# Where a GNN kernel forms its sums: column sums in ScalarE's lifts, the skip addition on VectorE, and the order of one VectorE step

**Profiler page.** The page is one execution under the profiler, slowest core; times in us unless marked ns, Lnnn a source line. Parts: engine busy times, 40 slices in busy tenths (PEclk is TensorE's granted clock), DMA queues, the critical chain, the costliest instruction groups (busy, mean ns, idle before and its releaser), DMA issues. The chain is left out here.

```text
span 13362.6 us, 184949 instructions
## 1 busy us (share of the span) xinstructions
PE 8693.3 (65%) x49289; PEld 6642.5 (50%) x49289; DVE 9108.5 (68%) x29960; ACT 6493.5 (49%) x15432; POOL 7112.5 (53%) x6481
## 2 busy tenths in 40 slices
PE   5663046666667778999999978556644656565830
PEld 5663036656665556777777755334422334333410
DVE  7885248878886557777777756466666878687930
ACT  4442025544555666666666656444444544353333
POOL 7775776646660003233322245477476757575757
PEclk9987567877888999999999999888877888797755
DMA  5653245545446873444444444333255656465632
GB/s 177 190 184 107 86 138 162 164 136 164 161 161 192 263 256 136 153 154 156 155 154 153 148 134 146 102 98 104 83 178 162 182 148 184 142 184 146 184 106 81
DMA packets 1073916, 2042.83 MB, mean 153 GB/s; under 512 B 179271, under 2 KB 338343, under 8 KB 1069183
## 3 DMA queue, kind: packets, MB, share of 16 engines
q1 hardware_dynamic: 891148, 1679.54, 38.0%
q0 software_dynamic: 175680, 347.00, 10.3%
q10 hardware_dynamic: 6066, 4.48, 0.1%
HBM read 1063.76 MB, written 982.31 MB: 153 GB/s over the span
## 5 line engine op out<-in xcount | busy, mean ns | idle before, releaser
L2555 POOL DMA_INDIRECT grows<-gat_tab,new_i x1568 | 1705.3, 1088 | 828.9 <-issue 505.8
L1567 POOL TENSOR_TENSOR res<-y,norm_rows 128x512 f32<-128x512 f32 x196 | 248.5, 1268 | 1605.1 <-ACT y L1759 1605.1
L2060 POOL DMA_INDIRECT grows<-tab_y,new_i x784 | 754.6, 963 | 525.5 <-issue 219.8
L2655 PE MATMUL pair<-turn_w,h_b 128*128 128x130 f32 x3144 | 507.5, 311 | 656.7 <-DVE h_b L2834 581.9
L1801 DVE SCALAR_TENSOR_TENSOR hl<-wt 128x512 f32<-128x512 f32 x588 | 524.8, 893 | 585.1 <-ACT wt L1735 585.1
L1759 ACT ACTIVATE y<-uo,mvs 128x128 f32<-128x128 f32 x1568 | 646.9, 485 | 551.6 <-DVE mvs L1869 551.5
L444 POOL TENSOR_TENSOR acc_p<-acc_p,s_out 128x512 f32<-128x512 f32 x392 | 593.1, 1513 | 522.8 <-DVE s_out L847 516.8
L1567 POOL TENSOR_TENSOR res<-yin,norm_rows 128x512 f32<-128x512 f32 x196 | 332.6, 1697 | 999.9 <-DMA yin<-tab_y 997.0
L565 PE MATMUL bank<-sage_r,s_ht 128*128 128x128 f32 x4704 | 688.0, 293 | 249.6 <-DVE s_out L847 123.4
L575 PE MATMUL bank<-ident,s_y 128*128 128x128 f32 x1179 | 271.7, 372 | 887.9 <-ACT s_y L669 886.5
L2655 PEld LDWEIGHTS pair<-turn_w,h_b 128*128 128x128 f32 x3144 | 436.3, 214 | 732.8 <-DVE h_b L2834 636.2
(11 more groups left out here) (501 smaller groups left out, 30477.4 us busy)
## 6 DMA issues: line engine op xcount, KB each, us to landing
gat_tab<-rows_o SPq DMA_DIRECT2D x776, 260.0 KB, 2.6
gat_tab<-eo SPq DMA_DIRECT2D x392, 260.0 KB, 2.7
spare<-gat_tab SPq DMA_DIRECT2D x392, 260.0 KB, 3.6
sage_tab<-s_out SPq DMA_DIRECT2D x388, 256.0 KB
spare<-own_x SPq DMA_DIRECT2D x294, 256.0 KB
zin<-sage_tab SPq DMA_DIRECT2D x146, 512.0 KB, 4.4
tab_y<-sk_yo SPq DMA_DIRECT2D x146, 512.0 KB, 6.9
tab_y<-y SPq DMA_DIRECT2D x194, 260.0 KB, 2.3
```

The costliest lines, as they stand in the source:

```text
L1567: pool.tensor_tensor(res[k][:, q % RES[k]], a, bc(b, GT), ALU.add).then_inc(d_res[k].h, 1)
L2060: pool.indirect_dma_start(out=arow[:, c % ring, :], out_offset=None, in_=src_tab[:, :], in_offset=bass.IndirectOffsetOnAxis(ap=new_i[:, c: ...
L2555: pool.indirect_dma_start(out=grows[:, c % ring, :], out_offset=None, in_=tab[:, :], in_offset=bass.IndirectOffsetOnAxis(ap=new_i[:, c:c + ...
L2655: mm = pe.matmul(pair[0][:, at:at + W], h_b[:, b % 4, j * D:(j + 1) * D], turn_w[:, L, :], start=True, stop=True)
```

**Timings so far.**

| stage (us from the start) | what its rows show |
|---|---|
| the whole profiled execution | 13364.99 us, span 13362.6 us |
| SAGE layer 0, `s_out` written 48.5 to 1108.2 | GpSimd (POOL) 157 of 200 us busy, 141 to 143 instructions in 200 us; VectorE (DVE) 167 to 176 of 200 |
| batch norm 0, to 1797 | POOL scatters, 144 to 155 of 200 us busy |
| SAGE layers 1 and 2, 1800.1 to 4037.5 (with batch norm 1 between) | DVE 160 to 166 of 200 us busy, PE 135 to 139, granted TensorE clock 0.80; one beat 10.96 us |
| skip pass, 4136.9 to 5024.1 | PE 154 to 155 of 200 us busy, clock 1.00; DMA share 0.82 to 0.85, 260 to 263 GB/s; one unit 6.01 us |
| dense chain, 5041.7 to 7676.0 | PE 187 to 188 of 200 us busy, clock 1.00; 13.5 us for each of 196 slots |
| GAT edge layers and output, to the end | not touched by the diff |

**Computes.**

```python
# N = 100000 nodes, D = 128, E = 50000 edges sorted by dst; three layers of this:
def _sage_bn_relu(x, src, dst, Wl, Wr, b, gamma, beta):
    agg = jax.ops.segment_sum(x[src], dst, num_segments=N)
    deg = jax.ops.segment_sum(jnp.ones_like(dst, dtype=x.dtype), dst, num_segments=N)
    mean_nbr = agg / jnp.maximum(deg, 1.0)[:, None]
    h = mean_nbr @ Wl + x @ Wr + b
    mu, var = jnp.mean(h, axis=0), jnp.var(h, axis=0)
    return jax.nn.relu(gamma * (h - mu) * jax.lax.rsqrt(var + EPS) + beta)
...
x = _layernorm(x + _L0_gnn_ref(x, ...))                                   # three SAGE layers, then the skip
x = _layernorm(x + relu(x @ W_self.T + b_self + (neigh_mean @ W_neigh.T + b_neigh)))
x = _layernorm(x + (x @ WS_w.T + WS_b + h_agg))                           # attention over neighbours
x = _layernorm(x + _L3_gnn_ref(x, ...))                                   # five GAT layers, leaky_relu between
```

**Modification.**

- SAGE layers, dense part: GpSimd's running sum `acc_p` (layers 1 and 2) and VectorE's additions of `s_out` to `acc_s` (layer 0) are gone. ScalarE's lift of the transposed rows, which feeds the product, also writes its own sum over the nodes (`accum_out`) to `x_sum`, one column per group.
- SAGE layers, edge part: in layers 0 and 1 VectorE adds the neighbour means `s_y`, before the product, to `acc_s` (`count_y`), where it added the product's result and, in layer 0, subtracted `s_zg`. Layer 2 keeps the former addition. `s_y` is scaled by `inv_last`, which is zero for slots that aren't the last of their node.
- `batch_norm` turns these sums of inputs into the sum of outputs by one or two products with the layer's weights, between two more handovers from VectorE to TensorE.
- Skip pass: TensorE no longer adds `xin` through an identity product; VectorE adds it as it copies the group from PSUM to `ub` in SBUF (`add_x`). Statistics and normalisation read `ub`, TensorE waits for `k_add` before it reuses a PSUM bank, and ScalarE's `norm` no longer waits for VectorE's `norm` of the same group.
- Dense chain: `residual(n - 11, OUT)`, which empties `bank[3]`, stands ahead of `leak(n - 10, 3)` on VectorE.

```diff
                 def _(pool):
-                    def total_d(q):
-                        m = parts(q // 2)
-                        pool.wait_ge(d_row.h, d_row.at(q + 1))
-                        if q >= 1:
-                            pool.wait_ge(d_summed.h, d_summed.at(q))
-                        pool.tensor_tensor(acc_p[0:m], acc_p[0:m], outd[0:m, q % DR, :, 0:D], ALU.add).then_inc(d_summed.h, 1)
...
                     def lift_d(q):
...
-                        lift_bn(s_ht[:, q % 2, :], T_D[:, :], first).then_inc(d_lifted.h, 1)
+                        m = parts(q // 2)
+                        o = s_ht[:, q % 2, :].rearrange("p (j n) -> p j n", j=GT)[:, :, 0:m]
+                        i = T_D[:, :].rearrange("p (j n) -> p j n", j=GT)[:, :, 0:m]
+                        if first:
+                            ins = act.activation(o, i, ACT.Identity, accum_out=x_sum[:, q:q + 1])
+                        else:
+                            ins = act.activation(o, i, ACT.Relu, bias=bn_col[:, 1:2], scale=bn_col[:, 0:1],
+                                                 accum_out=x_sum[:, q:q + 1])
+                        ins.then_inc(d_lifted.h, 1)
...
                     def mean(b):
...
                         if b >= 2:
                             act.wait_ge(n_turned.h, n_turned.at(b - 1))
+                            if l < 2:
+                                act.wait_ge(n_ysum.h, n_ysum.at(b - 1))
...
-                                                 scale=inv_cnt[:, c:c + 1])
+                                                 scale=inv_last[:, c:c + 1])
...
                     def count(b):
...
-                        gather_sum(acc_s[:, 0:n], "as", eo[:, b % OR, 0:n, 0:D], ALU.add)
+                        if l == 2:
+                            gather_sum(acc_s[:, 0:n], "as", eo[:, b % OR, 0:n, 0:D], ALU.add)
                         gather_sum(acc_q[:, 0:n], "aq", s_sqe[:, b % 2, 0:n], ALU.add)
                         if first:
-                            gather_sum(acc_s[:, 0:n], "as", s_zg[:, b % 3, 0:n], ALU.subtract)
                             gather_sum(acc_q[:, 0:n], "aq", s_sqg[:, b % 2, 0:n], ALU.subtract)
...
+                    def count_y(b):
+
+                        n = width(b)
+                        dve.wait_ge(n_mean.h, n_mean.at(b + 1))
+                        if b:
+                            dve.wait_ge(n_ysum.h, n_ysum.at(b))
+                        dve.tensor_tensor(acc_s[:, 0:n], acc_s[:, 0:n], s_y[:, b % 2, 0:n], ALU.add).then_inc(n_ysum.h, 1)
+
                     def count_d(q):
...
-                        if first:
-                            gather_sum(acc_s[0:m], "as", outd[0:m, q % DR, :, 0:D], ALU.add)
                         gather_sum(acc_q[0:m], "aq", s_sqd[0:m, q % 2], ALU.add)
...
                             if live(q):
                                 count_d(q)
+                        if l < 2 and 0 <= b - 1 < NB:
+                            count_y(b - 1)
                         if 0 <= b - 4 < NB:
                             count(b - 4)
...
                     def back(q):
...
                         if q >= 4:
-                            pe.wait_ge(k_act.h, k_act.at(q - 3))
-                            pe.wait_ge(k_dve.h, k_dve.at(q - 3))
+                            pe.wait_ge(k_add.h, k_add.at(q - 3))
                         o = total[q % 4]
-                        pe.matmul(o, ident[:, :], xin[:, u % ZR, q % 2 * GT:q % 2 * GT + GT, :].rearrange("p j d -> p (j d)"),
-                                  start=True, stop=False)
                         for j in range(GT):
-                            mm = pe.matmul(o[:, j * D:(j + 1) * D], ht[:, q % 2, j * D:(j + 1) * D], ident[:, :],
-                                           start=False, stop=j == GT - 1)
+                            mm = pe.transpose(o[:, j * D:(j + 1) * D], ht[:, q % 2, j * D:(j + 1) * D], ident[:, :])
...
                     def norm(q):
                         u = q // 2
-                        act.wait_ge(k_dve.h, k_dve.at(q + 1))
+                        act.wait_ge(k_fac.h, k_fac.at(u + 1))
...
+                    def add_x(q):
+                        u = q // 2
+                        dve.wait_ge(k_sum.h, k_sum.at(q + 1))
+                        if q >= 4:
+                            dve.wait_ge(k_act.h, k_act.at(q - 3))
+                            dve.wait_ge(k_dve.h, k_dve.at(q - 3))
+                        x4 = xin[:, u % ZR, q % 2 * GT:q % 2 * GT + GT, :]
+                        dve.tensor_tensor(ub[:, q % 4], total[q % 4].rearrange("p (j d) -> p j d", j=GT), x4, ALU.add)\
+                           .then_inc(k_add.h, 1)
...
                         if has(n - 1):
                             aggregate(n, n - 1, MEAN)
+                        if has(n - 11):
+                            residual(n - 11, OUT)
                         if has(n - 10):
                             leak(n - 10, 3)
                         if has(n - 4):
                             aggregate(n, n - 4, ATT)
                         if has(n - 11):
                             lift_rows(n - 11, 3)
-                            residual(n - 11, OUT)
                             stats(n - 11, OUT)
                             aggregate(n, n - 11, OUT)
```

More of the change, by code:

```diff
@@ L228, in gnn @@
         acc_q = sg("acc_q", [P, GT, D])
-        acc_p = sg("acc_p", [P, GT, D])
+        x_sum = sg("x_sum", [P, NGD])
+        inv_last = sg("inv_last", [P, COLP])
         s_rows = sg("s_rows", [P, RING * (D + 1)])
@@ L257, in gnn @@
         d_put = [sem(f"d_put{k}") for k in range(DR)]
-        d_turned, d_lifted, d_mult, d_row, d_squared, d_summed, d_sq_in, d_masked = (
-            sem(n) for n in ("d_turned", "d_lifted", "d_mult", "d_row", "d_squared", "d_summed", "d_sq_in", "d_masked"))
-        n_used, n_state, n_mean, n_turned, n_lifted, n_own_t, n_own_l, n_mult, n_row, n_row_g, n_squared, n_counted, n_slot, n_zero = (
+        d_turned, d_lifted, d_mult, d_row, d_squared, d_sq_in, d_masked = (
+            sem(n) for n in ("d_turned", "d_lifted", "d_mult", "d_row", "d_squared", "d_sq_in", "d_masked"))
+        n_used, n_state, n_mean, n_turned, n_lifted, n_own_t, n_own_l, n_mult, n_row, n_row_g, n_squared, n_counted, n_slot, n_ysum = (
             sem(n) for n in ("n_used", "n_state", "n_mean", "n_turned", "n_lifted", "n_own_t", "n_own_l", "n_mult", "n_row",
-                             "n_row_g", "n_squared", "n_counted", "n_slot", "n_zero"))
+                             "n_row_g", "n_squared", "n_counted", "n_slot", "n_ysum"))
         n_put = [sem(f"n_put{k}") for k in range(OR)]
@@ L366, in index_masks @@
                                      fx[:, 7:8])
+            dve.tensor_tensor(inv_last[:, 0:COLS], inv_cnt[:, :], lastm[:, :], ALU.mult)
             dve.tensor_copy(lrow[:, 0:1], sl_all[:, COLS - 1:COLS])
@@ L386, in chain_counts @@
             go(dve.reciprocal(inv_cnt_fix[:, :], inv_cnt_fix[:, :]))
+            go(dve.tensor_tensor(inv_last[:, COLS:COLP], inv_cnt_fix[:, :], has_fix[:, :], ALU.mult))
         def sage_layer(l):
@@ L448, in _ @@
                         pool.wait_ge(ld_idx.h, ld_idx.at(IDX))
[L449 to L457, removed]
+                    for b in range(NB):
                         if first and b == CB:
@@ L689, in lift_own @@
                             act.wait_ge(n_mult.h, n_mult.at(b - 1))
-                        lift_bn(s_ot[:, b % 2, 0:n * D], T_O[:, 0:n * D], first).then_inc(n_own_l.h, 1)
+                        if first:
+                            ins = act.copy(s_ot[:, b % 2, 0:n * D], T_O[:, 0:n * D])
+                        else:
+                            ins = act.activation(s_ot[:, b % 2, 0:n * D], T_O[:, 0:n * D], ACT.Relu, bias=bn_col[:, 1:2],
+                                                 scale=bn_col[:, 0:1])
+                        ins.then_inc(n_own_l.h, 1)
                     def square(b):
@@ L813, in count @@
                         dve.wait_ge(n_squared.h, n_squared.at(b + 1))
-                        gather_sum(acc_s[:, 0:n], "as", eo[:, b % OR, 0:n, 0:D], ALU.add)
+                        if l == 2:
+                            gather_sum(acc_s[:, 0:n], "as", eo[:, b % OR, 0:n, 0:D], ALU.add)
                         gather_sum(acc_q[:, 0:n], "aq", s_sqe[:, b % 2, 0:n], ALU.add)
                         if first:
-                            gather_sum(acc_s[:, 0:n], "as", s_zg[:, b % 3, 0:n], ALU.subtract)
                             gather_sum(acc_q[:, 0:n], "aq", s_sqg[:, b % 2, 0:n], ALU.subtract)
-                        go.need(done["as"])
+                        if l == 2:
+                            go.need(done["as"])
                         go.need(done["aq"])
                         dve.sem_inc(n_counted.h, 1)
+                    def count_y(b):
[4 more added lines that the diff above has]
```

(91 more changed lines are left out.)

23 lines of the change are left out of this document (9 added, 14 removed).

**Forecast.** Each stage has its own limit: a closed loop in SAGE layers 1 and 2, GpSimd's gathers in layer 0, VectorE in the skip pass, ScalarE's lifted rows in the dense chain. 85 + 10 - 8 + 75 + 50 = 212 us: 13140 us, range 13040 to 13240.

**Effect.** Faster: a run takes 3.8% less time than it did.

The changed kernel takes 12843.77 us (median of 4 runs, 12827.65 to 12870.46), against 13351.77 us before on the same chips (4 runs, 13335.94 to 13357.03). The ratio is 0.9623 with a 95% interval of 0.9605 to 0.9642: 3.8% faster, some 508 us, where 212 us were forecast, and outside the forecast range. The profiled execution is the slowest of the four, 12870.46 us.

The account below looks back on a forecast made before the run.

Parts of the forecast that it names:

- the closed loop and the first step: SAGE layers 1 and 2: without GpSimd's addition the first step takes 0.34 us, not 0.79; 196 beats, 85 us less.
- Layer 0, priced at 10 us: SAGE layer 0: GpSimd's gathers, 142 in 200 us, set the pace; VectorE's savings count only in the last beats, 10 us.
- Batch norms, priced at 8 us lost: Batch norms of layers 1 and 2: two handovers and some ten tiny operations more, some 4 us each, 8 us lost.
- Skip pass, priced at 75 us: Skip pass: identity product goes, VectorE becomes the limit; 5.5 us a unit against 6.01, 148 units, 75 us less.
- Dense chain, priced at 50 us: Dense chain: of TensorE's 0.85 us bank wait only 0.25 us is won, as lifted rows come late; 196 times, 50 us.
- The way to a slower kernel: SAGE lifts take 0.6 us more each, delaying means; skip pass gains nothing; about 13450 us; slower by over 0.2%: chance 0.06.

**Why the prediction was wrong.**

The kernel became 508 us faster where 212 us were forecast (13140 us, range 13040 to 13240; measured 12843.77). The main cause of the measured gain is that GpSimd's additions into `acc_p` left SAGE layers 1 and 2: taken out of the kernel before alone, they made these layers 231 us shorter, of 239 us that the whole change won there. They had delayed the first state step of every beat, from 0.34 to 0.79 us, and behind the longer idle time (3.1 to 3.2 us, not 2.69) more of TensorE's products ran at the low clock. The second cause is the earlier residual on VectorE, 137 us in the dense chain.

- **Layers 1 and 2, the closed loop and the first step: mechanism right, size wrong.** The step did fall from 0.79 to 0.34 us. The failing term was "0.45 us less in each of 196 beats, 85 us" (the product is 88): a full beat lost 1.13 us (11.37 to 10.24), and the layers 239 us. It took TensorE's rate as given. Of the 1.13 us, 0.46 lie between the dense result and TensorE's turn of the means, where the steps are, and 0.67 in TensorE's part behind it. A delay of 0.40 us put back on VectorE alone made the beats 0.97 us longer and the layers 178 us; with TensorE's idle time filled by needless products, the former kernel with all of GpSimd's additions was 131 us faster in these layers, at a clock of 0.97 in the stretch read, not 0.80. The row that could have shown it was there: products at 0.64 us a pair behind 3.1 us of idle time and at 0.39 us elsewhere. A second error was to price the loop from one beat: 10.96 us was a short one, every third took 12.24 us. The Trainium skill, TensorE: Matmul & The Clock Gate, section What's actually happening, says that the array runs at 1.2 GHz after idle time and at 2.4 GHz when it has been busy. The trace agrees: in all beats read the products at the low rate stand behind the idle time of 2.7 to 3.2 us, and filling it brought the clock to 0.97.
- **The same layers, the rest.** The first beats of a layer, which have no edge block, took 70 us in layer 1 before and 52 after (from the first dense result to the first edge result). GpSimd's additions stood in these too: with them alone taken out it is 54. In both layers that is some 35 of the 239 us, and it was not in the sum.
- **Layer 0, priced at 10 us, won 45.** The forecast had GpSimd's gathers set the pace, and that was right. What failed was to take their 142 in 200 us as fixed: with fewer additions on VectorE they took 1037 and not 1100 ns in the mean, and with three additions per beat put back 1114 ns, and the layer ended at 1213.3 us as before the change. The Trainium skill, SBUF — State Buffer, section Who interferes with whom, infers that a `tensor_tensor` on VectorE doesn't disturb GpSimd's descriptor generation, since one takes the shared read interface and the other needs the write interface. For these gathers the measurement differs, and it decides: the additions with two SBUF inputs made them 6 to 7% longer. Such a gather also reads its row numbers from a tile in SBUF, and which part of it became longer isn't shown. The same section says that an instruction of VectorE with two SBUF inputs contends with one of GpSimd that reads SBUF. The trace of layers 1 and 2 agrees: the first step took 0.79 us beside GpSimd's addition and 0.34 us without it.
- **Batch norms, priced at 8 us lost, cost almost nothing where it was read.** In that of layer 1, the time from the last `s_sqe` to the new rows of factors was 11.4 us before and 12.1 after: VectorE had waited 6.5 us for TensorE's column sums, and the two extra handovers take the place of most of that.
- **Skip pass, priced at 75 us, won 83.** 5.5 us a unit was right (6.01 before, 5.46 in the mean after), and so was the wait that goes: VectorE waited 347 us for TensorE in this stage before and 61 after. No run takes the two causes apart, the identity product gone and ScalarE freed from VectorE's norm. The forecast didn't ask what TensorE's clock would do with less work. It fell from 1.00 to 0.63 in the stretch read, and VectorE still waited for TensorE: of two units in a row, the one in which TensorE's turn back took 1.12 us lasted 5.47 us, and the one in which it took 0.67 us lasted 5.02. At 0.1 us in each of 148 units the wait would be 15 us and not 61, so the low clock costs an estimated 46 us at most; how much of that the stores, which come last in other units, would take isn't shown. So that the stage came out near its forecast is in part luck.
- **Dense chain, priced at 50 us, won 137.** The forecast was that the mean network's product would go on waiting for its operand once its PSUM bank was free earlier, and the failing step was "the lifted rows come from ScalarE only at 6003.64". That lift is of the next group: the product of a slot uses the lift of the slot before. So the bank was the only thing it waited for and the whole 0.85 us could go; 0.70 us of a slot went. With the former order put back alone, the chain took 2634.0 us, that of before, against 2497.7. TensorE is now busy 197 of 200 us, so that little idle time is left to win in this stage.
- **The way to a slower kernel, by lifts that take 0.6 us more each, didn't come.** The accumulating lifts cost one instruction of 0.19 us each (392 of 190 ns in layers 1 and 2), and that in ScalarE's slack: the full beats are 10.24 us with them, and 10.24 us in the kernel before with GpSimd's additions alone taken out, which has the former lifts.

Not shown: what decides for how many products behind the idle time the clock stays low, from about two pairs to all eight, and so why the beats lock into a pattern; and what GpSimd's additions cost at a clock that is always high, as with the idle time filled the part of a beat with the steps grew by 0.81 us.

**What to carry to other kernels.**

Where TensorE's clock falls behind a wait inside a loop, a small delay can cost more than it lasts (0.40 us cost 0.97 a beat here): compare the duration of the same product across several beats, and price a beat by the mean of many, not by one. Additions on GpSimd aren't free just because GpSimd has idle time: ask which operation of VectorE runs beside them, and whether it is the one the loop waits for. A lighter load on TensorE can lower its clock: ask whether another engine waits for it. When a row names a wait, find out of which group the operand is before taking a second engine as its limit.

**What the runs showed of the hardware.**

- Loops with the clock in them lock into patterns: 10.24 us in nearly every full beat of these layers in the changed kernel and in that of before without GpSimd's additions, 10.96, 10.91 and 12.24 us in turn with 0.45 us more in the first step.
- TensorE's needless products (about 2.3 us a beat) made a kernel 1% faster (0.9904) with the clock at 0.97 in the stretch read and not 0.80.
- An operation of VectorE of 0.34 us stood for 1.88 us beside an addition of GpSimd, and VectorE's sums of `s_sqd` took 1096 ns in the mean in layers 1 and 2 with GpSimd's additions and 710 ns in the changed kernel.
- Gathers of GpSimd took 1.31 us in the mean beside VectorE's additions of two SBUF tiles in layer 0, and 0.94 to 0.96 us beside anything else.
